# Value projection of a non-local block: high and low weights side by side in one 512-column matmul

## The chip, the cores and the metric

The kernel runs on one core of one Trainium2 chip. The metric is the time of one execution on the device in microseconds (us). Three runs of the kernel before gave 2000.42, 2006.67 and 2004.15 us, median 2004.15 us.

## The reference, cut to what matters

x has 2 images of 512 channels and 64 x 64 = 4096 positions. After a group normalisation, each image goes through a self-attention block, and the result is added to x:

```python
x = x + block(_gn(x), ...)
# block, for xf of shape (2, 512, 4096), TC = 256:
g_vec  = mean(softmax(xf, axis=2) * xf, axis=2)
kv_in  = concatenate([broadcast(g_vec), xf], axis=1)
q = proj(proj(xf, q_w1), q_w2)
k = proj(proj(kv_in, k_w1), k_w2)
v = proj(kv_in, v_w)                      # 256 x 4096
attn = softmax(einsum('bcn,bcm->bnm', q, k) * 256 ** -0.5)
out  = proj(einsum('bnm,bcm->bcn', attn, v), o_w)
```

proj is a matrix product over channels, a gain and an offset for each output channel, and a ReLU. The change touches v.

## The kernel before, in words

Every operand of a matrix product is split into a high part (rounded to fp32r) and a low part (what is left). A product is then three matmuls on TensorE (PE): high by high, high by low, low by high, added up in PSUM. Elementwise work is spread over VectorE (DVE), ScalarE (ACT) and GpSimd (POOL); SyncE (SP) issues the DMAs. Everything is written by hand, one program for each engine, with semaphores between them. START = 8 is an offset of counters that must not be zero.

One image goes through three stages.

1. Queries: 8 blocks of 512 positions, `q1` and `q2`.
2. Keys and values: 8 blocks of 512 positions. PE's program for a block is `values_k2` (four value tiles of 128 positions, `values`, then the second key projection) and then `k1` of the next block. This is the stage that the change touches, from about 148 to 256 us of the trace for the first image and from about 1123 to 1232 us for the second.
3. Attention: 32 tiles of 128 queries, each with scores against all keys, exponentials, a turn of the probabilities through DVE and DMA, and the product with the values (`context`, lines 872 to 887). This stage is most of the time.

In the second stage, a block goes like this. `k1` (lines 835 to 843) is 24 matmuls of 512 columns, 12 into each of two banks. It needs the split of the block's x, `x_hi` and `x_lo`: `pe.wait_ge(xl_ready, ... kv_half(b, blk, 1) + 1)`. Then `values` (lines 855 to 862) runs for u = 0 to 3. Here x is the stationary operand and the weights `w_hi`, `w_lo` are the moving one, since v is needed with positions in the partitions: for each of 4 chunks of 128 channels three matmuls of 256 columns, so 12 for a tile and 48 for a block. Tile u goes to bank 4 + u, columns 0 to 255. Then the second key projection, 12 matmuls of 512 columns, which needs `h_hi` and `h_lo`, what k1 gave after ReLU and split.

x_hi and x_lo have one buffer. So the x of the next block can be split only when the value tiles have read it: ACT copies half h of x to x_hi (`x_high_half`, line 577) once tiles 0 and 1 (h = 0) or 2 and 3 (h = 1) are done, and DVE computes x_lo of that half (`x_low_half`, line 1037). The order of DVE's work is written out in `kv_block` (lines 1092 to 1109):

```python
k1_high(b, blk)                 # h_hi
v_add(g, 0); v_high(g, blk, 0)  # value tiles 0 and 1
x_low_half(b, blk + 1, 0)
v_low(g, blk, 0)
v_add(g, 2)                     # value tiles 2 and 3
x_low_half(b, blk + 1, 1)
v_high(g, blk, 2); v_low(g, blk, 2)
split_k(b, blk, 0); split_k(b, blk, 1)
```

`v_add` (line 1074) reads two banks of PSUM at once, 2 x 256 columns, adds the offset `v_bias` and writes `v_tmp`. `v_high` (line 1082) and `v_low` (line 1086) apply the ReLU and split into `v_hl`. In the last block of an image there is no next x, and two `q_low` stand ahead of `v_add(g, 0)`.

When half h of x_lo is written, SP loads that half of the x after next (`load_next_x`, line 416), POOL normalises it (`normalise`, line 271, four instructions for a half) and then computes h_lo of the block (`h_low`, line 281).

Of the kernel before, what the change touches and what calls it, by code (L numbers as in the profile page):

```python
# [20 lines left out]
F32R = mybir.dt.float32r  # L21
ALU = mybir.AluOpType
# [3 lines left out]
P = 128  # L26
BATCH, C, HW, TC = 2, 512, 4096, 256
GROUP = 16
NC = C // P
# [3 lines left out]
TPB = BLK // P  # L33
# [17 lines left out]
WK1, WV, WK2 = 0, 4, 8  # L51
NWQ, NWKV = 6, 10
NW = NWQ + NWKV

RING_V, RING_S, RING_CTX = 4, 4, 2
# [10 lines left out]
def build(nc, x, w_proj, w_glob, w_out, affine, v_affine, ident_in, group_in, out):  # L66
    with ExitStack() as ctx:
        def sem(name):
            return ctx.enter_context(nc.semaphore(name))

        def sb(name, shape, dt=F32, stack=ctx):
            return stack.enter_context(nc.sbuf_tensor(name, shape, dt))
# [57 lines left out]
        with ExitStack() as region:  # L130
            x_blk = sb("x_blk", [P, NC, BLK], F32, region)
            x_hi = sb("x_hi", [P, NC, BLK], F32R, region)
            h_hi = sb("h_hi", [P, NO, BLK], F32R, region)
            x_lo = sb("x_lo", [P, NC, BLK], F32R, region)
            h_lo = sb("h_lo", [P, NO, BLK], F32R, region)
            w_hi = sb("w_hi", [P, NWKV, TC], F32R, region)
            w_lo = sb("w_lo", [P, NWKV, TC], F32R, region)
            lin = sb("lin", [P, 2 * NO, BLK], F32, region)
            v_tmp = sb("v_tmp", [P, 2, TC], F32, region)
            v_bias = sb("v_bias", [P, TC], F32, region)  # L140


        probs = sb("probs", [P, NCH + 1, CHUNK])
        with ExitStack() as region:
            sb("pt_raw_gap", [P, 3 * CHUNK], F32, region)
# [20 lines left out]
        ps = ctx.enter_context(nc.psum_tensor("ps", [P, 8, BLK], F32))  # L166
        S_BANK, CTX_BANK, CT_BANK, O_BANK, V_BANK = 0, 4, 6, 7, 4
# [23 lines left out]
        q1_ready, q2_ready, k1_ready, k2_ready = sem("q1_ready"), sem("q2_ready"), sem("k1_ready"), sem("k2_ready")  # L191
        q1_out, q2_out, k1_out, k2_out = sem("q1_out"), sem("q2_out"), sem("k1_out"), sem("k2_out")
        h_hi_done, h_split, k_hi_done, k_split = sem("h_hi_done"), sem("h_split"), sem("k_hi_done"), sem("k_split")
        v_ready, v_read, v_hi_done, v_split = (
            sem("v_ready"), sem("v_read"), sem("v_hi_done"), sem("v_split"))
        q_stored = sem("q_stored")
# [16 lines left out]
        def key_cols(j):  # L213
            return slice(j * BLK, (j + 1) * BLK)
# [592 lines left out]
        def _(pe):  # L807
            def three(out_ap, terms, done):

                n = len(terms)  # L810
                for k, (w, m) in enumerate(terms):
                    last = nc.tensor.matmul(out_ap, w, m, start=(k == 0), stop=(k == n - 1))  # L812
                last.then_inc(done, 1)
# [31 lines left out]
            def values_k2(b, blk):  # L845
                for u in range(TPB):
                    if u == 2:
                        pe.wait_ge(glob_done, b + 1)
                    values(b * NBLK + blk, u)
                pe.wait_ge(h_split, START + 2 * results(b, 0, 0) + NBLK * NO + blk * NO + NO)  # L850
                for oc in range(NO):
                    pe.wait_ge(k2_out, START + results(b, blk, oc) + 1 - NO)
                    linear(NO + oc, w_hi, w_lo, WK2, NO, oc, h_hi, h_lo, k2_ready)

            def values(g, u):
                pe.wait_ge(v_read, START + g * TPB + u + 1 - RING_V)
                cols = slice(u * P, (u + 1) * P)
                terms = []
                for c in range(NC):
                    terms += [(x_hi[:, c, cols], w_hi[:, WV + c]), (x_hi[:, c, cols], w_lo[:, WV + c]),  # L860
                              (x_lo[:, c, cols], w_hi[:, WV + c])]
                three(ps[:, V_BANK + u % RING_V, 0:TC], terms, v_ready)

            def score(t, slot, j):
                pe.wait_ge(scores_copied, START + t * NJ + j + 1 - RING_S)
# [156 lines left out]
        def _(dve):  # L1022
# [51 lines left out]
            def v_add(g, u):  # L1074
                n = g * TPB + u
                dve.wait_ge(v_ready, n + 2)
                dve.wait_ge(v_split, START + n)
                nc.vector.tensor_tensor(v_tmp[:], ps[:, V_BANK + u:V_BANK + u + 2, 0:TC],
                                        v_bias[:].rearrange("p (a c) -> p a c", a=1).broadcast_to([P, 2, TC]), ALU.add)\
                    .then_inc(v_read, 2)  # L1080

            def v_high(g, blk, u):
# [9 lines left out]
            def kv_block(b, blk, last):  # L1092
                g = b * NBLK + blk
                k1_high(b, blk)
                if last:
                    q_low(b * NT, 0)
                    q_low(b * NT + 1, 1)
                v_add(g, 0)
                v_high(g, blk, 0)
                if not last:  # L1100
                    x_low_half(b, blk + 1, 0)
                v_low(g, blk, 0)
                v_add(g, 2)
                if not last:
                    x_low_half(b, blk + 1, 1)
                v_high(g, blk, 2)
                v_low(g, blk, 2)
                split_k(b, blk, 0)
                split_k(b, blk, 1)
# [255 lines left out]
            for n in range(NBLK):  # L1365
                dve.wait_ge(img_in[n], 16)
                for c in range(NC):
                    last = nc.vector.bn_stats(bn_part[:, c, n], x_img[:, c, key_cols(n)])
# [58 lines left out]
```

## Time and profile before

| | |
|---|---|
| median of 3 runs | 2004.15 us |
| time of the profiled execution | 2003.63 us |
| its span in the trace | 2001.8 us |
| busy: PE | 1906.6 us, 95% |
| busy: PE weight load | 1618.6 us, 81% |
| busy: DVE | 1206.4 us, 60% |
| busy: ACT | 896.9 us, 45% |
| busy: POOL | 897.3 us, 45% |
| mean granted clock of PE | 0.986 of full speed |

The span is what the profiler recorded between the first and the last instruction; the execution takes 1.8 us more. PE here is the matmuls, and the weight loads (PEld) overlap them. A matmul's recorded time overlaps that of the next one, so the rate is read from the distance of two starts, not from a duration. L812 is the one line through which all projections and scores go; L1078 is `v_add`, L1040 `x_low_half`, L1084 `v_high`, L1089 `v_low`, L582 the copy to x_hi.

### The profile page before, as it was taken

Reading aid. Unit: us, or ns where it says so; the run is one execution under the profiler, and the core shown is the slowest. Engines: PE = TensorE matmul, PEld = TensorE weight load, DVE = VectorE, ACT = ScalarE, POOL = GpSimd, SP = SyncE. Lnnn points to the kernel's source line nnn. Section 1 sums busy time; section 2 is a strip of 40 time slices with the busy share of each in tenths; the row PEclk is TensorE's granted clock in tenths of the full one; section 3 lists DMA queues with packets and bytes.
Section 4 is the critical chain, followed back from the end, with each engine's and each line's share of the span. In section 5 each row is a group of like instructions: output and inputs, shape, how many; then the busy total and the mean of one; then the engine's idle time right before and its main releaser. Section 6 shows DMA issues by size and latency. Waiting matters only on the chain.

```text
span 2001.8 us, 31229 instructions
## 1 busy us (share of the span) xinstructions
PE 1906.6 (95%) x9656; PEld 1618.6 (81%) x9656; DVE 1206.4 (60%) x2244; ACT 896.9 (45%) x1283; POOL 897.3 (45%) x516
## 2 busy tenths in 40 slices
PE   1789999999999999999988899999999999999998
PEld 0678888888888888888867788888888888888886
DVE  8976666565556565655669666655554555555552
ACT  1654444444444444444457443444444443444343
POOL 0245534444444434444444462544445453444344
PEclk9889999999999999999989999999999999999999
DMA  6022234454544545455572221444545444444443
GB/s 239 32 74 73 68 96 115 132 125 132 130 132 119 141 100 141 113 142 125 134 267 79 84 63 52 119 109 121 123 118 133 111 118 105 121 105 120 121 118 102
DMA packets 223146, 232.74 MB, mean 116 GB/s; under 512 B 21504, under 2 KB 189696, under 8 KB 223104
## 3 DMA queue, kind: packets, MB, share of 16 engines
q1 hardware_dynamic: 223104, 232.23, 43.1%
q8 instruction: 21, 0.34, 0.1%
q14 instruction: 21, 0.17, 0.0%
HBM read 72.76 MB, written 25.17 MB: 49 GB/s over the span
## 4 chain that ended last, share of the span: by engine, by line
PE 84%; issue 6%; DVE 3%; POOL 2%; DMA 2%; SPq 1%; ACT 1%; POOLq 0%; DVEq 0%; ACTq 0%
PE ps L812 50%; PE ps L881 22%; PE ps L885 12%; POOL h_lo L285 1%; DMA x_img<-in_x_dram 1%; PE ps L895 1%; POOL w_lo L304 1%; SPq L445 1%; SPq L384 1%; DVE x_blk L1027 1%; DMA w_raw<-in_w_proj_dram 0%; DVE max_part L1362 0%; POOL pt_lo L311 0%; POOL w_raw L298 0%; DMA pt_raw<-turned_first 0%
## 5 line engine op out<-in xcount | busy, mean ns | idle before, releaser
L311 POOL TENSOR_TENSOR pt_lo<-pt_raw,pt_hi 128x1024 fp32r<-128x1024 f32 x256 | 619.6, 2436 | 780.2 <-ACT pt_hi L659 779.7
L1138 DVE TENSOR_SCALAR_CACHE_REDUCE probs<-ps 128x512 f32<-128x512 f32 x512 | 350.5, 690 | 507.4 <-PE ps L812 494.8
L881 PE MATMUL ps<-v_hl,pt_hi 128*128 128x512 f32 x2048 | 519.3, 395 | 1.1 <-ACT pt_hi L659 1.1
L881 PEld LDWEIGHTS ps<-v_hl,pt_hi 128*128 128x128 f32 x2048 | 369.1, 189 | 68.8 <-ACT pt_hi L659 1.5
L659 ACT CAST pt_hi<-pt_raw 128x1024 fp32r<-128x1024 f32 x256 | 267.3, 1044 | 329.3 <-DMA pt_raw<-probs 312.9
L812 PE MATMUL ps<-k_hi,q_hi 128*128 128x512 f32 x1024 | 399.3, 390 | 0.0
L812 PE MATMUL ps<-k_lo,q_hi 128*128 128x512 f32 x1024 | 398.9, 390 | 0.0
L812 PE MATMUL ps<-k_hi,q_lo 128*128 128x512 f32 x1024 | 398.7, 389 | 0.0
L1151 DVE STREAM_TRANSPOSE probs<-probs 128x1024 f32<-128x1024 f32 x248 | 308.9, 1245 | 112.3 <-ACT probs L651 99.3
L651 ACT ACTIVATE probs<-probs,neg_max 128x1024 f32<-128x1024 f32 x256 | 292.3, 1144 | 41.3 <-DVE neg_max L1163 41.3
L885 PEld LDWEIGHTS ps<-v_hl,pt_lo 128*128 128x128 f32 x2048 | 279.7, 191 | 22.6 <-POOL pt_lo L311 2.6
L885 PE MATMUL ps<-v_hl,pt_lo 128*128 128x256 f32 x2048 | 286.4, 283 | 1.1 <-POOL pt_lo L311 1.1
L812 PEld LDWEIGHTS ps<-k_hi,q_lo 128*128 128x128 f32 x1024 | 192.2, 188 | 40.3
L812 PEld LDWEIGHTS ps<-k_hi,q_hi 128*128 128x128 f32 x1024 | 192.4, 188 | 39.6 <-DVE probs L1138 0.8
L812 PEld LDWEIGHTS ps<-k_lo,q_hi 128*128 128x128 f32 x1024 | 192.4, 188 | 38.0
L673 ACT CAST ct_hi<-ps 128x256 fp32r<-128x256 f32 x64 | 23.8, 372 | 432.2 <-PE ps L895 432.2
L285 POOL TENSOR_TENSOR h_lo<-lin,h_hi 128x512 fp32r<-128x512 f32 x60 | 81.7, 1377 | 138.2 <-DVE h_hi L1047 105.8
L277 POOL TENSOR_SCALAR x_blk<-x_blk,neg_mean,rstd 128x256 f32<-128x256 f32 x112 | 77.4, 704 | 82.3 <-DMA x_blk<-in_x_dram 82.3
L268 POOL TENSOR_TENSOR y_out<-y_out,x_res 128x512 f32<-128x512 f32 x60 | 80.5, 1350 | 35.4 <-ACT y_out L680 35.4
L1189 DVE TENSOR_TENSOR q_lo<-q_raw,q_hi 128x256 fp32r<-128x256 f32 x64 | 72.7, 1138 | 9.1 <-ACT q_hi L645 9.1
L812 PE MATMUL ps<-w_hi,x_hi 128*128 128x256 f32 x256 | 72.7, 284 | 0.0
L1027 DVE TENSOR_SCALAR x_blk<-x_img,neg_mean,rstd 128x512 f32 (+1 forms) x72 | 72.1, 1061 | 0.8 <-issue 0.5
(133 smaller groups left out, 2196.6 us busy)
## 6 DMA issues: line engine op xcount, KB each, us to landing
pt_raw<-probs SPq DMA_DIRECT2D x1000, 128.0 KB, 2.7
x_res<-in_x_dram SPq DMA_DIRECT2D x96, 256.0 KB, 3.4
x_img<-in_x_dram SPq DMA_DIRECT2D x16, 1024.0 KB, 11.7
out_dram<-y_out SPq DMA_DIRECT2D x60, 256.0 KB, 2.5
x_blk<-in_x_dram SPq DMA_DIRECT2D x28, 512.0 KB, 3.8
q_scratch<-lin SPq DMA_DIRECT2D x32, 256.0 KB, 2.0
q_raw<-q_scratch SPq DMA_DIRECT2D x64, 128.0 KB, 2.5
pt_raw<-turned_first SPq DMA_DIRECT2D x24, 128.0 KB, 2.7
```

Of the source, the lines that this page charges most:

```text
L268: nc.gpsimd.tensor_tensor(row, row, x_res[:, co % 2], ALU.add)\
L277: last = nc.gpsimd.tensor_scalar(x_blk[:, c, cols], x_blk[:, c, cols], neg_mean[:, c:c + 1], rstd[:, c:c + 1], ALU.add, ALU.mult)
L285: nc.gpsimd.tensor_tensor(h_lo[:, oc], lin[:, oc], h_hi[:, oc].bitcast(F32), ALU.subtract)\
L311: nc.gpsimd.tensor_tensor(pt_lo[:, at].rearrange("p m (a j) -> p m a j", a=NQ), pt_raw[:, c].rearrange("p a m j -> p m a j"), pt_hi[:, at] ...
L651: nc.scalar.activation(probs[:, c + 1], probs[:, c + 1], ACT.Exp, bias=neg_max[:, parity:parity + 1], accum_out=row_sums[:, parity, c:c + ...
L659: nc.scalar.copy(pt_hi[:, place(c, last)].rearrange("p m (a j) -> p m a j", a=NQ), pt_raw[:, c].rearrange("p a m j -> p m a j")).then_inc( ...
L812: last = nc.tensor.matmul(out_ap, w, m, start=(k == 0), stop=(k == n - 1))
L881: nc.tensor.matmul(bank, pt_hi[:, at, k], v_hl[:, m], start=(m == 0), stop=False)
L885: last = nc.tensor.matmul(bank[:, 0:TC], pt_lo[:, at, k], v_hl[:, m, 0:TC], start=False, stop=(m == NT - 1))
L1027: last = nc.vector.tensor_scalar(x_blk[:, c], source(c), neg_mean[:, c:c + 1], rstd[:, c:c + 1], ALU.add, ALU.mult)
L1138: nc.vector.tensor_scalar(score_cols(j), ps[:, S_BANK + j % RING_S], SCALE, None, ALU.mult, ALU.max, accum_out=blk_max[:, j:j + 1]).then_i ...
L1151: nc.vector.transpose(probs[:, c].rearrange("p (r m j) -> p r m j", r=NQ, m=KT), probs[:, c + 1].rearrange("p (m r j) -> p r m j", r=NQ, m ...
```

## The change

The two halves of the split value weights come to lie in one tensor, `w_hl`, high and low one behind the other, with `w_hi` and `w_lo` as views of it. In `values`, the high part of x meets 256 columns of high and 256 columns of low weights in one matmul of 512 columns, into a whole bank: columns 0 to 255 hold high by high, columns 256 to 511 high by low. The low part of x meets the high weights in matmuls of 256 columns, added into columns 0 to 255. A tile is 4 matmuls of 512 columns and 4 of 256. `v_add` becomes two instructions: one adds v_bias to columns 256 to 511 of the two banks, the second adds columns 0 to 255 to that, behind a wait on the new semaphore `v_half`. Nothing else is different.

```diff
--- before.py
+++ after.py
@@ -133,13 +133,13 @@
             h_hi = sb("h_hi", [P, NO, BLK], F32R, region)
             x_lo = sb("x_lo", [P, NC, BLK], F32R, region)
             h_lo = sb("h_lo", [P, NO, BLK], F32R, region)
-            w_hi = sb("w_hi", [P, NWKV, TC], F32R, region)
-            w_lo = sb("w_lo", [P, NWKV, TC], F32R, region)
+            w_hl = sb("w_hl", [P, 2, NWKV, TC], F32R, region)
             lin = sb("lin", [P, 2 * NO, BLK], F32, region)
             v_tmp = sb("v_tmp", [P, 2, TC], F32, region)
             v_bias = sb("v_bias", [P, TC], F32, region)
 
 
+        w_hi, w_lo = w_hl[:, 0], w_hl[:, 1]
         probs = sb("probs", [P, NCH + 1, CHUNK])
         with ExitStack() as region:
             sb("pt_raw_gap", [P, 3 * CHUNK], F32, region)
@@ -191,6 +191,7 @@
         q1_ready, q2_ready, k1_ready, k2_ready = sem("q1_ready"), sem("q2_ready"), sem("k1_ready"), sem("k2_ready")
         q1_out, q2_out, k1_out, k2_out = sem("q1_out"), sem("q2_out"), sem("k1_out"), sem("k2_out")
         h_hi_done, h_split, k_hi_done, k_split = sem("h_hi_done"), sem("h_split"), sem("k_hi_done"), sem("k_split")
+        v_half = sem("v_half")
         v_ready, v_read, v_hi_done, v_split = (
             sem("v_ready"), sem("v_read"), sem("v_hi_done"), sem("v_split"))
         q_stored = sem("q_stored")
@@ -855,11 +856,13 @@
             def values(g, u):
                 pe.wait_ge(v_read, START + g * TPB + u + 1 - RING_V)
                 cols = slice(u * P, (u + 1) * P)
-                terms = []
+                bank = ps[:, V_BANK + u % RING_V]
                 for c in range(NC):
-                    terms += [(x_hi[:, c, cols], w_hi[:, WV + c]), (x_hi[:, c, cols], w_lo[:, WV + c]),
-                              (x_lo[:, c, cols], w_hi[:, WV + c])]
-                three(ps[:, V_BANK + u % RING_V, 0:TC], terms, v_ready)
+                    nc.tensor.matmul(bank, x_hi[:, c, cols], w_hl[:, :, WV + c], start=(c == 0), stop=False)
+                for c in range(NC):
+                    last = nc.tensor.matmul(bank[:, 0:TC], x_lo[:, c, cols], w_hi[:, WV + c], start=False,
+                                            stop=(c == NC - 1))
+                last.then_inc(v_ready, 1)
 
             def score(t, slot, j):
                 pe.wait_ge(scores_copied, START + t * NJ + j + 1 - RING_S)
@@ -1075,8 +1078,11 @@
                 n = g * TPB + u
                 dve.wait_ge(v_ready, n + 2)
                 dve.wait_ge(v_split, START + n)
-                nc.vector.tensor_tensor(v_tmp[:], ps[:, V_BANK + u:V_BANK + u + 2, 0:TC],
+                nc.vector.tensor_tensor(v_tmp[:], ps[:, V_BANK + u:V_BANK + u + 2, TC:2 * TC],
                                         v_bias[:].rearrange("p (a c) -> p a c", a=1).broadcast_to([P, 2, TC]), ALU.add)\
+                    .then_inc(v_half, 1)
+                dve.wait_ge(v_half, g * (TPB // 2) + u // 2 + 1)
+                nc.vector.tensor_tensor(v_tmp[:], v_tmp[:], ps[:, V_BANK + u:V_BANK + u + 2, 0:TC], ALU.add)\
                     .then_inc(v_read, 2)
 
             def v_high(g, blk, u):
```

## Rows read from the trace of the kernel before

**Rows 1.** The page: busy time of each engine.

```profile
PE 1906.6 (95%) x9656; PEld 1618.6 (81%) x9656; DVE 1206.4 (60%) x2244; ACT 896.9 (45%) x1283; POOL 897.3 (45%) x516
```

**Rows 2.** Chain that ended last, from 125 to 280 us: start, us, what.

```profile
157.29 109.51 PE ps L812 x636
```

**Rows 3.** Timeline of PE, one block: start, us, instruction.

```profile
171.38 0.49 PE L812 MATMUL ps<-x_hi,w_hi 128*128 128x512 f32 x1
171.71 0.39 PE L812 MATMUL ps<-x_hi,w_lo 128*128 128x512 f32 x1
...
176.95 0.28 PE L812 MATMUL ps<-w_hi,x_hi 128*128 128x256 f32 x1
...
179.70 0.28 PE L812 MATMUL ps<-w_hi,x_lo 128*128 128x256 f32 x1
...
185.45 0.48 PE L812 MATMUL ps<-x_hi,w_hi 128*128 128x512 f32 x1
```

**Rows 4.** Timeline of DVE, the same block.

```profile
180.18 0.69 DVE L1078 TENSOR_TENSOR v_tmp<-ps,v_bias 128x512 f32<-128x512 f32 x1 [1.79 <-PE ps L812]
181.03 0.59 DVE L1084 TENSOR_SCALAR v_hl<-v_tmp 128x512 f32 x1
181.54 1.21 DVE L1040 TENSOR_TENSOR x_lo<-x_blk,x_hi 128x1024 fp32r<-128x1024 f32 x1
...
183.49 0.69 DVE L1078 TENSOR_TENSOR v_tmp<-ps,v_bias 128x512 f32<-128x512 f32 x1
184.09 1.22 DVE L1040 TENSOR_TENSOR x_lo<-x_blk,x_hi 128x1024 fp32r<-128x1024 f32 x1
```

**Rows 5.** Timeline of DVE, three blocks later.

```profile
222.42 0.69 DVE L1078 TENSOR_TENSOR v_tmp<-ps,v_bias 128x512 f32<-128x512 f32 x1 [1.54 <-PE ps L812]
223.25 0.43 DVE L1084 TENSOR_SCALAR v_hl<-v_tmp 128x512 f32 x1
223.59 1.22 DVE L1040 TENSOR_TENSOR x_lo<-x_blk,x_hi 128x1024 fp32r<-128x1024 f32 x1
...
225.55 0.69 DVE L1078 TENSOR_TENSOR v_tmp<-ps,v_bias 128x512 f32<-128x512 f32 x1
226.28 1.22 DVE L1040 TENSOR_TENSOR x_lo<-x_blk,x_hi 128x1024 fp32r<-128x1024 f32 x1
```

**Rows 6.** Timeline of ACT, the block of rows 5.

```profile
225.19 1.05 ACT L582 CAST x_hi<-x_blk 128x1024 fp32r<-128x1024 f32 x1 [1.89 <-PE ps L812]
```

**Rows 7.** Timeline of PE, first matmul of k1, two blocks in a row.

```profile
227.68 0.44 PE L812 MATMUL ps<-x_hi,w_hi 128*128 128x512 f32 x1
...
241.72 0.44 PE L812 MATMUL ps<-x_hi,w_hi 128*128 128x512 f32 x1
```

**Rows 8.** Timeline of POOL, block 0 and the block of rows 4.

```profile
151.89 1.29 POOL L285 TENSOR_TENSOR h_lo<-lin,h_hi 128x512 fp32r<-128x512 f32 x1 [0.36 <-DVE h_hi L1058]
...
178.79 2.54 POOL L285 TENSOR_TENSOR h_lo<-lin,h_hi 128x512 fp32r<-128x512 f32 x2
```

**Rows 9.** Timeline of DVE, block 0 of the first image.

```profile
152.56 0.91 DVE L1084 TENSOR_SCALAR v_hl<-v_tmp 128x512 f32 x1 [0.15 <-DVE v_tmp L1078]
153.39 1.21 DVE L1040 TENSOR_TENSOR x_lo<-x_blk,x_hi 128x1024 fp32r<-128x1024 f32 x1
```

**Rows 10.** Timeline of DVE: third score bank copied, after the last block.

```profile
260.12 0.69 DVE L1138 TENSOR_SCALAR_CACHE_REDUCE probs<-ps 128x512 f32<-128x512 f32 x1 [0.44 <-PE ps L812]
```

**Rows 11.** Timeline of PE: first matmul of k1 in block 0.

```profile
157.29 0.49 PE L812 MATMUL ps<-x_hi,w_hi 128*128 128x512 f32 x1 [0.97 <-DVE x_lo L1040]
```

**Rows 12.** Windows: span, busy us (count) of PE, PEld, DVE, ACT, POOL; granted clock, DMA share, GB/s.

```profile
1053.00:1056.40 3.40, 1.84 (x8) 1.23 (x7) 3.25 (x4) 3.40 (x7) 0.92 (x1) 1.00 0.52 192
...
90.50:93.90 3.40, 3.13 (x7) 2.48 (x8) 3.40 (x5) 2.85 (x5) 2.85 (x3) 0.50 0.06 22
```

**Rows 13.** Timeline of PE in the query stage.

```profile
90.77 0.79 PE L812 MATMUL ps<-x_hi,wq_hi 128*128 128x512 f32 x1 [2.39 <-DVE x_lo L1034]
...
1055.20 0.49 PE L812 MATMUL ps<-x_hi_odd,wq_hi 128*128 128x512 f32 x1 [1.56 <-DVE x_lo_odd L1034]
```

## The prediction

> **What bounds the kernel now.** The page comes first: PE is busy for 95% of the span [rows 1]. That says that a saving on PE may count and that other engines have room on average, and no more. So the second view is the chain of waits over the stage that the change touches. From 157.29 us on it is one piece, 109.51 us of L812 in 636 matmuls [rows 2]: seven blocks of keys and values and the first scores, with PE never visibly waiting. A reader who stops here would expect DVE to have time for anything.
>
> The third view is the timeline of one block, PE beside DVE. A block is 14.07 us, from the first matmul of k1 to the next one's, 171.38 to 185.45. That first matmul needs x_lo of half 1. DVE writes it from 184.09 for 1.22 us [rows 4], so it ends at 185.31, and PE starts at 185.45. Its matmuls follow each other at (176.95 - 171.71) / 23 = 0.228 us; the first takes 0.33, from 171.38 to 171.71 [rows 3]. So PE is already late by about 0.1 us in a block: x_lo arrives just in time. DVE's path to it has hardly a hole from v_add(0) at 180.18, which starts when value tile 1 is done. **DVE's path from value tile 1 to x_lo is as long as what PE has left of the block**, though DVE idles 1.79 us ahead of v_add(0). That idle time lies before tile 1 is ready and can't be used.
>
> **PE's part of the change.** A tile is 12 matmuls of 256 columns now. Their distance is (179.70 - 176.95) / 23 = 0.120 us [rows 3], so 1.435 us. After, it is 4 of 512 columns at 0.228 and 4 of 256 at 0.120, 1.39 us: 0.045 us less a tile, 0.18 a block, 2.9 for all 64 tiles. The columns streamed are the same; what goes is the fixed part of four matmuls, since twice the columns cost 0.228 and not 0.240. The other bound is no saving at all. The Trainium skill, "TensorE: Matmul & The Clock Gate", section "Wait — 56ns, not 53.3ns?", has for back-to-back matmuls the columns over 2.4 GHz plus about 2.5 ns; these rows have 0.120 and 0.228, which is 13 ns over the columns. By the page a tile would gain 10 ns and the sum below would be about 1.3 us higher.
>
> **DVE's part.** 32 instructions are added, one for each pair of tiles. The form is v_add's, which takes 0.69 us [rows 4]. The second one waits for the first's result. The rows have that pattern: from v_add to v_high, which waits for v_tmp, it is 0.85 us [rows 4] and 0.83 [rows 5]. Where the next instruction needs nothing of it, as from v_add(2) at 183.49 to x_lo at 184.09, it is 0.60 [rows 4]. I take 0.83 for each added instruction, since it is followed by one that waits for it (v_high) or waits itself; the low end is 0.60, the high end 0.85. The Trainium skill, "VectorE: DVE Perf Modes", section "The DRAIN you can't avoid", says that a semaphore after each instruction in a chain of copies costs nothing extra. These rows disagree, 0.83 against 0.60, and by the page the sum below would be some 6 us lower.
>
> Both stand ahead of x_lo of half 1, 1.66 us. Queued behind the wait on v_half are v_high, both x_low_half, v_low and the k splits; who waits for x_lo is PE's k1, and SP's next load of x with POOL's normalise and h_low behind it. POOL now ends h_lo at 178.79 + 2.54 = 181.33 [rows 8], and PE needs it after the four tiles, at 176.95 + 48 x 0.120 = 182.7: 1.4 us of room. SP's first load goes out one added instruction earlier against the next k1, so that the room grows. Without it PE would wait ahead of the second key projection as well.
>
> **One block, worked out.** Some blocks run DVE a little faster than rows 4: with POOL's h_lo over before v_high, v_high takes 0.43 us and x_lo starts 0.34 behind it [rows 5], where with POOL at work it is 0.59 and 0.51 [rows 4, 8]. After the change v_high comes 0.83 later against PE and POOL is done, so I take rows 5 for all blocks. There, from v_add(0) to the next k1, it is 227.68 - 222.42 = 5.26 us [rows 5, 7]. Of this 0.13 is a wait for ACT's x_hi, which ends at 226.24 [rows 6], where DVE could have gone at 225.55 + 0.60; it vanishes. So, from k1 on:
> - k1: 5.57 us (176.95 - 171.38) [rows 3]
> - tiles 0 and 1 to their last matmul: 8 x 0.228 + 7 x 0.120 = 2.66
> - from that start to v_add(0): 180.18 - 179.70 = 0.48 [rows 3, 4]
> - DVE to k1 as now: 5.26 - 0.13 = 5.13
> - two added instructions: 1.66
>
> Sum 15.50 us against 14.07, and 14.04 in rows 7: +1.43 a block. PE's own work would be 5.57 + 4 x 1.39 + 12 x 0.228 = 13.9, so it waits 1.6 us in each, some 1.5 of it as recorded idle. Only tiles 0 and 1 help; what tiles 2 and 3 save is waited away. Six blocks of an image (1 to 6) have this form, 12 in all: +17.2 us.
>
> **Block 0** has PE already waiting for x_lo, 0.97 us [rows 11]. In it v_high overlaps POOL's h_lo, which ends at 151.89 + 1.29 = 153.18 [rows 8], starts at 152.56, takes 0.91 and lets x_lo start at 153.39 [rows 9]. After the change v_high starts at 152.56 + 0.83 = 153.39, clear of POOL, and x_lo at 153.73: 0.34 later, not 0.83. With the second pair, 1.17 us, twice 1.2: +2.4 us.
>
> **The last block** has no k1 behind it. PE gains its 0.18 us; DVE's delay meets DVE waiting for scores, 0.44 us at 260.12 [rows 10], and then nothing is left of it. Twice: -0.4 us. If that cover were gone, DVE's copies would hold the scores by up to 1.7 us.
>
> The new layout of the weights moves no byte and adds no instruction: nothing. The wait instructions are within the 0.83.
>
> **Sum:** 17.2 + 2.4 - 0.4 = +19.2 us, against the profiled execution's own 2003.63 us (2001.8 in the span): 2022.8. The median of the runs is 0.5 us higher, so I give 2023.4. That is 1.0% slower; about 0.3%, 6 us, can be told from no change.
>
> **The clock.** In the query stage PE idles 2.39 us ahead of 90.77 [rows 13] and is then at half clock, 0.50 from 90.5 on: 7 matmuls in 3.4 us [rows 12], where 15 would go, a loss of up to 1.6. An idle of 1.56 us ahead of 1055.20 [rows 13] brought none, the granted clock is 1.00 [rows 12]. The new wait in a block is about 1.5, below that; the one in block 0 would be 0.97 + 1.17 = 2.1, between the two.
>
> **The rivals.**
> 1. As forecast, but the clock falls after block 0's wait in one image or both, 1.6 us each: 2025 to 2026.6. For it: 2.1 is nearer to 2.39 than to 1.56. Against: it did not fall at 0.97 or 1.56. Chance 0.22.
> 2. The clock falls after the waits of other blocks too. In half of 12 blocks that is some 10 us more: 2033 or above. Against: 1.56 did nothing. Chance 0.05.
> 3. The added instruction costs 0.60, as the page's rule has it: 12 x (1.43 - 0.46) + 2 x (1.2 - 0.23) - 0.4 = 13.2, so 2017.3. Against: both v_high in rows 4 and 5 start 0.83 to 0.85 after their v_add. Chance 0.05.
> 4. The 512-column matmul, whose moving operand is now two pieces of 256 that lie apart, saves nothing: tiles 0 and 1 give back 0.09 a block, the last blocks 0.4, so 2025. Against: nothing but that no row shows such an operand. Chance 0.06.
> 5. **Not slower:** DVE's added work is covered. Place: x_lo of half 1 against k1. If PE had more than 1.66 us left after x_lo, only PE's 2.9 us would show: 2001.2, within 0.3%. It decides from a room of 1.66 us on; rows 3 and 4 show a room of minus 0.1. For it stands only DVE's idle 1.79 us before v_add(0), and DVE's 60%. Chance 0.04.
>
> The forecast has the rest, 0.58. The range takes in cases 1, 3 in part and 4, and the spread of the runs (2000.4 to 2006.7): 2016 to 2030. It leaves out cases 2 and 5. Faster by over 0.3% would need more than twice what PE can save: 0.01. Within 0.3%: case 5 and a little of case 3, 0.05. Slower: 0.94.
>
> **What would show it.** Right: PE waits for DVE's x_lo ahead of k1 in 14 blocks, about 1.5 us each and 2.1 in block 0; k1 to k1 is 15.5 us; the two adds start 0.83 us apart; x_lo of half 1 starts 0.6 us after the second add; a tile takes 1.39 us; the attention stage is as before. Wrong: PE's starts in this stage show no wait (case 5), the adds lie 0.6 apart (case 3), a granted clock of 0.50 between 160 and 250 us (cases 1 and 2), a tile of 1.43 us (case 4), or a new wait for h_lo ahead of the second key projection.

## The result, and the profile after

The changed kernel took 2022.37 us (median of 6 runs, 2017.96 to 2024.09) against 2004.52 us (6 runs, 2000.06 to 2006.67). The ratio is 1.0093, 95% interval 1.0082 to 1.0104. The medians differ by 17.9 us, the ratio stands for 18.6; 19.2 had been forecast. The profiled execution took 2022.47 us, 18.8 more than the one before, and its span is 2020.7 us, 18.9 more.

The page of the changed kernel, busy time and the chain by line:

```profile
PE 1907.8 (94%) x9400; PEld 1606.5 (80%) x9400; DVE 1222.7 (61%) x2276; ACT 896.4 (44%) x1283; POOL 903.7 (45%) x516
...
PE ps L813 43%; PE ps L884 22%; PE ps L888 11%; PE ps L861 2%; DMA x_img<-in_x_dram 1%; DVE x_lo L1043 1%; DVE v_tmp L1081 1%; SPq L446 1%; POOL h_lo L286 1%; PE ps L863 1%; SPq L385 1%; POOL w_hl L305 1%; PE ps L898 1%; DVE v_tmp L1085 1%; DVE v_hl L1095 0%
```

PE has 256 matmuls less (9400, [rows 1] has 9656), and DVE 32 instructions and 16.3 us more. The shares hardly move; the page alone would not tell where 19 us went. The chain does: x_lo, v_tmp and v_hl of DVE are on it now.

The waits of the changed kernel between 140 and 275 us (engine, line, what it waited for: us in total, times, longest):

```profile
PE ps L813 <- DVE x_lo L1043: 9.3, 7, 2.1
DVE v_tmp L1081 <- PE ps L863: 9.2, 6, 1.6
```

Seven waits of PE for x_lo in an image, 9.3 us, as many as forecast; those ahead of the k1 of blocks 2 to 7 are 1.2 us and not 1.5; before there was one of 0.97 [rows 11]. DVE still idles for PE too, ahead of the first add. The two wait for each other in turn: a chain that goes through both.

PE and DVE in one block of the changed kernel:

```profile
177.02 0.72 PE L813 MATMUL ps<-x_hi,w_hl 128*128 128x512 f32 x2 [1.20 <-DVE x_lo L1043]
...
182.60 1.07 PE L861 MATMUL ps<-w_hl,x_hi 128*128 128x512 f32 x4
183.51 0.64 PE L863 MATMUL ps<-w_hl,x_lo 128*128 128x256 f32 x4
183.98 1.09 PE L861 MATMUL ps<-w_hl,x_hi 128*128 128x512 f32 x4
...
185.38 1.09 PE L861 MATMUL ps<-w_hl,x_hi 128*128 128x512 f32 x4
...
192.32 0.72 PE L813 MATMUL ps<-x_hi,w_hl 128*128 128x512 f32 x2 [1.21 <-DVE x_lo L1043]
```

```profile
185.67 0.69 DVE L1081 TENSOR_TENSOR v_tmp<-ps,v_bias 128x512 f32<-128x512 f32 x1 [1.54 <-PE ps L863]
186.47 0.69 DVE L1085 TENSOR_TENSOR v_tmp<-v_tmp,ps 128x512 f32<-128x512 f32 x1
187.31 0.43 DVE L1090 TENSOR_SCALAR v_hl<-v_tmp 128x512 f32 x1 [0.15 <-DVE v_tmp L1085]
187.65 1.22 DVE L1043 TENSOR_TENSOR x_lo<-x_blk,x_hi 128x1024 fp32r<-128x1024 f32 x1
188.78 0.68 DVE L1095 SCALAR_TENSOR_TENSOR v_hl<-v_tmp,v_hl 128x512 f32 x1
189.57 0.69 DVE L1081 TENSOR_TENSOR v_tmp<-ps,v_bias 128x512 f32<-128x512 f32 x1
190.37 0.69 DVE L1085 TENSOR_TENSOR v_tmp<-v_tmp,ps 128x512 f32<-128x512 f32 x1
190.97 1.22 DVE L1043 TENSOR_TENSOR x_lo<-x_blk,x_hi 128x1024 fp32r<-128x1024 f32 x1
```

These answer to [rows 3] and [rows 4]. A block is 192.32 - 177.02 = 15.30 us, was 14.07. A tile is 185.38 - 183.98 = 1.40 us, was 1.44. The adds start 0.80 us apart, and after the second pair x_lo follows 0.60 later. From 185.67 to 192.32 there is no hole on DVE into which more could go.

**Where the time went.** For all runs below I read the stage of keys and values between two marks on DVE: the start of the second v_bias instruction, ahead of it, and the start of the first neg_max behind it (the row maximum of the first attention tile, negated). For the changed kernel, first image:

```profile
150.06 0.42 DVE L1335 TENSOR_TENSOR v_bias<-v_bias,vaff 128x256 f32<-128x256 f32 x1
```

and neg_max at 279.11: 129.05 us. The second image has 127.66. Before, it was 119.27 (148.30 to 267.57) and 119.13 (1123.90 to 1243.03). So 256.71 against 238.40: +18.3 of the span's +18.9 us. It divides so:
- Block 0, mark to first k1 of block 1: 160.13 - 150.06 = 10.07, was 157.29 - 148.30 = 8.99. +1.1 in each image, 2.2.
- Six blocks, k1 to k1: 93.26 us (160.13 to 253.39), was 84.43; +8.8 in the first image, and 91.84 against 84.29, +7.6 in the second. One block of the first image took 16.89 us; the others 15.3.
- Last block: 25.72 against 25.85, -0.1 each.

Outside the marks the two traces differ by +1.8, -1.3 and +0.1 us (ahead of the first stage, between the two, behind the second), 0.6 in sum. The value tiles do not run in these stretches, and pe_alone below differs from the kernel before by 3.5 us between the two stages alone: so the stage sums tell more than the whole times.

That one block of 16.89 is the clock. Window of the changed kernel (columns as in [rows 12]) and the PE row ahead of it:

```profile
160.10:163.50 3.40, 3.37 (x9) 2.68 (x10) 3.01 (x6) 0.00 (x0) 2.52 (x3) 0.57 0.54 160
```

```profile
160.13 0.84 PE L813 MATMUL ps<-x_hi,w_hl 128*128 128x512 f32 x2 [2.06 <-DVE x_lo L1043]
```

PE idled 2.06 us, then 9 matmuls ran in 3.4 us, most at half clock (0.57 on average), where 15 fit at full clock. It cost 16.89 - 15.3 = 1.6 us. In the second image a wait of 2.05 us in the same place brought no fall.

### The profile page after: what moved, and what is told of

It reads as the page before. It is cut to its first block, busy times and chain, and to the rows that moved or that the text cites. A ratio compares the mean times of both kernels' runs of the same rounds, so it can differ in the third digit from the quotient of the medians.

```text
span 2020.7 us, 30781 instructions
## 1 busy us (share of the span) xinstructions
PE 1907.8 (94%) x9400; PEld 1606.5 (80%) x9400; DVE 1222.7 (61%) x2276; ACT 896.4 (44%) x1283; POOL 903.7 (45%) x516
## 4 chain that ended last, share of the span: by engine, by line
PE 80%; issue 8%; DVE 4%; DMA 3%; POOL 2%; SPq 2%; ACT 1%; DVEq 0%; POOLq 0%; ACTq 0%
PE ps L813 43%; PE ps L884 22%; PE ps L888 11%; PE ps L861 2%; DMA x_img<-in_x_dram 1%; DVE x_lo L1043 1%; DVE v_tmp L1081 1%; SPq L446 1%; POOL h_lo L286 1%; PE ps L863 1%; SPq L385 1%; POOL w_hl L305 1%; PE ps L898 1%; DVE v_tmp L1085 1%; DVE v_hl L1095 0%
## 5 line engine op out<-in xcount | busy, mean ns | idle before, releaser
L888 PEld LDWEIGHTS ps<-v_hl,pt_lo 128*128 128x128 f32 x2048 | 279.8, 191 | 21.8 <-POOL pt_lo L312 2.1
L278 POOL TENSOR_SCALAR x_blk<-x_blk,neg_mean,rstd 128x256 f32<-128x256 f32 x112 | 82.1, 746 | 93.1 <-DMA x_blk<-in_x_dram 93.0
L813 PE MATMUL ps<-x_hi,w_hl 128*128 128x512 f32 x256 | 84.7, 413 | 26.9 <-DVE x_lo L1043 18.6
L813 PEld LDWEIGHTS ps<-x_hi,w_hl 128*128 128x128 f32 x256 | 49.5, 199 | 43.5 <-issue 24.4
```

The costliest lines, as they stand in the source:

```text
L278: last = nc.gpsimd.tensor_scalar(x_blk[:, c, cols], x_blk[:, c, cols], neg_mean[:, c:c + 1], rstd[:, c:c + 1], ALU.add, ALU.mult)
L888: last = nc.tensor.matmul(bank[:, 0:TC], pt_lo[:, at, k], v_hl[:, m, 0:TC], start=False, stop=(m == NT - 1))
```

## The experiments

Twelve more kernels ran. The stage sum is both images between the marks, in one execution; "block" is k1 to k1, blocks undisturbed by the clock. The ratio is that of the whole time, over all runs. The diffs below are shortened.

| kernel | stage sum, us | against before | block, us | ratio (95% interval) |
|---|---|---|---|---|
| before | 238.40 | | 14.07 | |
| changed | 256.71 | +18.3 | 15.3 | 1.0093 (1.0082, 1.0104) |
| pe_alone | 238.25 | -0.2 | 14.1 | 0.9989 (0.9980, 0.9998) |
| dve_alone | 259.77 | +21.4 | 15.39 | 1.0105 (1.0090, 1.0121) |
| no_wait_add | 251.41 | +13.0 | 15.0, 15.1 | 1.0060 (1.0046, 1.0073) |
| third_add | 293.35 | +55.0 | 16.75 | 1.0239 (1.0225, 1.0253) |
| after_reorder | 241.82 | +3.4 | 14.44 | 1.0008 (0.9999, 1.0017) |
| before_reorder | 237.55 | -0.9 | 14.1 | 0.9993 (0.9984, 1.0002) |
| after_both_moves | 241.29 | +2.9 | 14.3 to 14.6 | 1.0002 (0.9992, 1.0011) |
| before_both_moves | 237.03 | -1.4 | 14.04 | 0.9989 (0.9980, 0.9998) |
| pe_alone_act | 237.72 | -0.7 | 13.87 | 0.9994 (0.9985, 1.0003) |
| after_act | 260.22 | +21.8 | 15.3 | 1.0096 (1.0080, 1.0111) |
| after_moves_act | 236.69 | -1.7 | 13.87 | 0.9984 (0.9975, 0.9992) |
| before_moves_act | 238.90 | +0.5 | 14.05 | 1.0010 (1.0001, 1.0018) |

### The two halves of the change, each alone

```diff
 pe_alone (against the changed kernel)
-  tensor_tensor(v_tmp, ps[.., TC:2 * TC], v_bias, ADD).then_inc(v_half, 1)
-  dve.wait_ge(v_half, ..)
-  tensor_tensor(v_tmp, v_tmp, ps[.., 0:TC], ADD).then_inc(v_read, 2)
+  tensor_tensor(v_tmp, ps[.., 0:TC], v_bias, ADD).then_inc(v_read, 2)
```

> PE's half of the change alone: the 512-column matmuls, and VectorE reads columns 0 to 255 of a bank in one instruction, as before. High x by low weights is computed and left out of v. My theory (VectorE's path to x_lo decides, PE's saving is small): a block goes from 14.07 to PE's own 13.9 us, 12 times -0.2, last block -0.2 each, so -2 to -3 us, ratio 0.9985 to 0.999. Rival, the 512-column matmul with a moving operand in two pieces is dearer or saves nothing: no gain or a loss, ratio 1.000 or above. Rival, the added time of the change lies on PE: ratio near 1.009.

```diff
 dve_alone (against the changed kernel)
-  for c: matmul(bank, x_hi[c], w_hl[:, :, WV + c])
+  for c: matmul(bank[TC:2 * TC], x_hi[c], w_lo[WV + c])
+  for c: matmul(bank[0:TC], x_hi[c], w_hi[WV + c])
   for c: matmul(bank[0:TC], x_lo[c], w_hi[WV + c])
```

> VectorE's half of the change alone: 12 matmuls of 256 columns for a tile, as before, with high x by low weights going to columns 256 to 511, and two adds behind each other. v is complete. My theory: all of the loss stays and PE's small gain goes: +18 to +21 us against the kernel before, ratio 1.009 to 1.0105. Rival, VectorE's added work is hidden and the loss comes from PE's new form: ratio within 0.3% of 1.

DVE's half carries all of the loss, 1.0105. PE in dve_alone waits as in the changed kernel:

```profile
191.93 0.72 PE L813 MATMUL ps<-x_hi,w_hl 128*128 128x512 f32 x2 [1.15 <-DVE x_lo L1045]
```

Its block is 0.1 us longer than the changed kernel's, 15.39 to 15.3: that is the saving of tiles 0 and 1, the only part of PE's gain that the forecast let through in these blocks. Its stages are 3.1 us longer than the changed kernel's: 1.2 from this, 0.3 from the two last blocks, and the rest a second fall of the clock, for one block in each image took 16.97 and 17.03 us.

PE's half alone has a ratio within what I expected, by luck: the mechanism was not what I thought. Its two stages are 0.2 us shorter and not 2 to 3. Its profiled span is 3.1 us shorter, but that lies between the two stages, 852.82 us against 856.33, where the change does nothing. Its block stayed at 14.1 us (two of twelve took 13.92 and 13.98) and did not go to PE's own 13.9. DVE and POOL in it:

```profile
194.81 0.76 DVE L1087 TENSOR_SCALAR v_hl<-v_tmp 128x512 f32 x1
195.49 1.21 DVE L1043 TENSOR_TENSOR x_lo<-x_blk,x_hi 128x1024 fp32r<-128x1024 f32 x1
```

```profile
192.74 2.55 POOL L286 TENSOR_TENSOR h_lo<-lin,h_hi 128x512 fp32r<-128x512 f32 x2
```

Value tile 1 was ready earlier, but v_high took 0.76 us where it takes 0.43 undisturbed: it ended only after POOL's h_lo, at 192.74 + 2.55 = 195.29. What PE and DVE gained, v_high waited away.

### What an added instruction costs

In no_wait_add the wait is for the pair of tiles before; nothing waits between the two adds.

```diff
 no_wait_add (against the changed kernel)
-  tensor_tensor(v_tmp, ps[.., TC:2 * TC], v_bias, ADD).then_inc(v_half, 1)
-  dve.wait_ge(v_half, ..)
-  tensor_tensor(v_tmp, v_tmp, ps[.., 0:TC], ADD).then_inc(v_read, 2)
+  dve.wait_ge(v_half, ..)
+  tensor_tensor(v_side, ps[.., TC:2 * TC], v_bias, ADD).then_inc(v_half, 1)
+  tensor_tensor(v_tmp, ps[.., 0:TC], v_bias, ADD).then_inc(v_read, 2)
```

> The changed kernel with the second add made independent of the first: the first one writes a tile that nothing reads, the second adds v_bias to columns 0 to 255, and the wait between them is gone. Left out of v: high x by low weights. Same instructions, same sizes. Theory, the distance of the two adds has a part that is the dependence (0.80 us in the trace of the change, about 0.61 for independent neighbours): 2 times 0.19 us in 14 blocks, -4 to -6 us against the changed kernel, ratio to the kernel before 1.006 to 1.0075. Rival, a semaphore between two VectorE instructions costs nothing extra: ratio 1.009, and the adds still 0.8 us apart.

```profile
182.47 0.69 DVE L1083 TENSOR_TENSOR v_side<-ps,v_bias 128x512 f32<-128x512 f32 x1 [1.58 <-PE ps L864]
183.08 0.68 DVE L1086 TENSOR_TENSOR v_tmp<-ps,v_bias 128x512 f32<-128x512 f32 x1
```

The adds start 0.61 us apart and not 0.80; the two stages are 5.3 us shorter, of which 1.6 is the fall of the clock that it did not have. So a chain through v_tmp costs 0.19 us per link over an independent pair. A block has two such links, 0.38 us, but got shorter by 0.3 us in the first image and 0.2 in the second; where the rest went was not followed. The edit takes out the wait and the dependence together, so the runs do not tell which of the two costs the 0.19 us. The Trainium skill, "VectorE: DVE Perf Modes", section "The DRAIN you can't avoid", has measured for a chain of copies that a semaphore after each costs nothing extra; for this pair, with the wait and the dependence, the difference is 0.19 us.

```diff
 third_add (against the changed kernel)
-  tensor_tensor(v_tmp, v_tmp, ps[.., 0:TC], ADD).then_inc(v_read, 2)
+  tensor_tensor(v_tmp, v_tmp, ps[.., 0:TC], ADD).then_inc(v_third, 1)
+  dve.wait_ge(v_third, ..)
+  tensor_tensor(v_tmp, v_tmp, v_tmp, MAX).then_inc(v_read, 2)
```

> The changed kernel with a third instruction of the same size behind the two adds, v_tmp = max(v_tmp, v_tmp), with a wait of its own; v is unchanged. It is a second dose of what the change added. Theory, each instruction on the path to x_lo costs its distance: 2 times 0.8 us in 14 blocks, +22 us over the changed kernel, ratio 1.0205. PE then idles about 2.8 us ahead of k1, more than the 2.39 us that went before half clock in the query stage, so the clock may fall in every block as well, 1.6 us each: up to 1.030. Rival, VectorE has room and the first dose's loss was something else: ratio below 1.014.

A second dose brought +1.45 us a block (16.75 to 15.3), 20.3 in 14. In the last block of an image, where the forecast had hidden the first dose, another 1.65 us showed, 3.3 in two: that cover is used up. The rest of the 36.6 us over the changed kernel, 13, is the clock: in the first image the blocks 1 to 6 took 19.44, 18.32, 16.75, 16.74, 19.66 and 18.34 us. PE's rows ahead of the fourth and the fifth of these, and two windows from the latter (229.6 on, 233.0 on):

```profile
215.23 0.73 PE L813 MATMUL ps<-x_hi,w_hl 128*128 128x512 f32 x2 [2.65 <-DVE x_lo L1043]
...
231.97 1.22 PE L813 MATMUL ps<-x_hi,w_hl 128*128 128x512 f32 x2 [2.65 <-DVE x_lo L1043]
```

```profile
229.60:233.00 3.40, 1.03 (x3) 0.84 (x4) 3.15 (x5) 1.01 (x1) 1.00 (x2) 0.76 0.43 141
233.00:236.40 3.40, 3.40 (x9) 2.63 (x8) 2.34 (x5) 0.00 (x0) 3.40 (x4) 0.50 0.52 154
```

The same idle of 2.65 us went without a fall at 215.23 and with one at 231.97. So the second dose cost more than its wait: 36.6 us in the stages, of which 23.6 are delay and 13 are clock.

### Is it the order of the queue?

```diff
 after_reorder, before_reorder (the same edit on either kernel)
   v_low(g, blk, 0)
-  v_add(g, 2)
   x_low_half(b, blk + 1, 1)
+  v_add(g, 2)
   v_high(g, blk, 2)
```

> The changed kernel with x_low_half(1) moved ahead of v_add(2) in VectorE's program, nothing left out. My theory (the loss is the order of VectorE's queue, not its work): x_lo of half 1 then waits only for ScalarE's x_hi, 1.05 us after tile 3, and takes 1.22, less than the second key projection's 2.75, so that PE never waits ahead of k1: 13.9 us a block, block 0 without its wait, -4 to -6 us against the kernel before, ratio 0.997 to 0.998. Rival, VectorE has too much work for a block: the moved adds delay h_hi and POOL's h_lo, PE waits ahead of the second key projection, ratio 1.003 to 1.009.

> The kernel before with the same move, nothing left out. It is what the move is worth without the change. My theory: 0.1 us in each of 12 blocks and about 1 us in block 0 of each image: -2.5 to -3.5 us, ratio 0.998 to 0.999; the changed kernel with the move is then ahead of it by PE's saving alone, 64 tiles of 0.045 us, 2 to 3 us. Rival, the move does nothing since VectorE is not on the path: ratio 1.000.

The move took 15 of the 18.3 us back (1.6 of it the clock's), with the same instructions: so the place in DVE's queue made the loss. But the block was 14.44 us, not 13.9, and after_reorder at 1.0008 missed my range of 0.997 to 0.998. My rival had PE wait ahead of the second key projection; it did not. In after_reorder:

```profile
197.10 1.17 DVE L1090 TENSOR_SCALAR v_hl<-v_tmp 128x512 f32 x1
198.20 1.21 DVE L1043 TENSOR_TENSOR x_lo<-x_blk,x_hi 128x1024 fp32r<-128x1024 f32 x1
```

```profile
189.22 6.26 POOL L278 TENSOR_SCALAR x_blk<-x_blk,neg_mean,rstd 128x256 f32<-128x256 f32 x8 [5.66 <-DMA x_blk<-in_x_dram]
195.45 2.55 POOL L286 TENSOR_TENSOR h_lo<-lin,h_hi 128x512 fp32r<-128x512 f32 x2
```

v_high(0) takes 1.17 us and x_lo can start at 198.20, just past the end of h_lo at 198.00. x_lo of half 0 lets SP load the next half, POOL starts on it, and so on to h_lo: a closed loop. In the block before, x_lo of half 0 started at 183.76, 14.44 us earlier: the loop is as long as the block. before_reorder gained 0.9 us of stage where I expected 2.5 to 3.5; its v_high(0) takes 1.4 to 1.6 us in five blocks of the first image. The second theory is POOL's loop, and a second move was to open it:

```diff
 after_both_moves, before_both_moves (on top of the first move)
   v_add(g, 0)
-  v_high(g, blk, 0)
   x_low_half(b, blk + 1, 0)
+  v_high(g, blk, 0)
   v_low(g, blk, 0)
```

> The changed kernel with two moves in VectorE's program, nothing left out: x_low_half(0) ahead of v_high(0), and x_low_half(1) ahead of v_add(2). The run with the second move alone gave 1.0008, a block of 14.44 us and a v_high(0) stretched to 1.17 us until POOL's h_lo ended. My theory now: x_low_half(0), SP's load (4.1 us), POOL's normalise and h_lo (8.8 us) and the stretched v_high(0) ahead of the next x_low_half(0) are a closed loop of 14.44 us, and x_low_half(0) ahead of v_high(0) opens it: PE's own 13.9 us a block, ratio 0.997 to 0.998. Rival, VectorE's and POOL's work as such bound the block: it stays at 14.3 us or more, ratio 1.000 or above.

> The kernel before with the same two moves, nothing left out. Theory (closed loop through POOL opened, then PE bounds): a block of 14.05 us, PE's own, and block 0 without its 0.97 us of idle: ratio 0.998 to 0.9995, 2 to 3 us behind the changed kernel with the moves. Rival, PE's saving of the change is worth nothing in any order: the two come out equal, within 1 us.

That failed for the changed kernel: 14.3 to 14.6 us. The trace of after_both_moves shows why:

```profile
197.16 2.13 DVE L1043 TENSOR_TENSOR x_lo<-x_blk,x_hi 128x1024 fp32r<-128x1024 f32 x1
```

```profile
195.66 2.55 POOL L286 TENSOR_TENSOR h_lo<-lin,h_hi 128x512 fp32r<-128x512 f32 x2
```

Now x_lo itself is stretched, from 1.22 to 2.13 us, and ends at 199.29, 1.1 us after h_lo (198.21). The loop was not opened, since x_lo is held until h_lo ends as v_high was. The kernel before with both moves did reach 14.04 us, though x_lo is stretched there too (1.85 us), and it came out ahead of the changed kernel with the moves (stage sum 237.03 against 241.29), where I had it 2 to 3 us behind. Which instructions are held fits the Trainium skill, "VectorE: DVE Perf Modes", section "Two Vector instructions with no wait between them", by which an instruction with two SBUF inputs, or one in a two-port mode, reads through an SBUF interface that GpSimd shares. Here v_high (one SBUF input) and x_lo (two) were held; that v_high runs in such a mode no run shows. The second add, one input in SBUF and one in PSUM, was not held: in block 0 of the changed kernel it ran beside h_lo and took its 0.69 us.

```profile
154.27 0.69 DVE L1085 TENSOR_TENSOR v_tmp<-v_tmp,ps 128x512 f32<-128x512 f32 x1
```

```profile
153.65 1.30 POOL L286 TENSOR_TENSOR h_lo<-lin,h_hi 128x512 fp32r<-128x512 f32 x1 [0.37 <-DVE h_hi L1061]
```

### Relieving POOL

```diff
 after_moves_act, before_moves_act, after_act, pe_alone_act
 POOL, keys and values:
-  for h in range(2): normalise(b, blk + 1, h)
+  normalise(b, blk + 1, 0)
 ScalarE, finish_k1, between its two reads of k1:
+  act.wait_ge(x_in[1], ..)
+  for c: activation(x_blk[c, HALF:], x_blk[c, HALF:], Identity, bias=x_off[c], scale=rstd[c])
```

The first two have both moves as well; after_act and pe_alone_act have neither. VectorE also computes x_off, neg_mean times rstd, once for an image.

> The changed kernel with both moves, and the normalise of half 1 taken from POOL to ScalarE, between its two reads of k1 (x times rstd plus an offset, the same values but for rounding); nothing left out. With both moves alone a block was 14.3 to 14.6 us, and x_low_half(0) took 1.9 to 2.1 us, until POOL's h_lo ended. My theory: POOL, with 6.6 us of normalise and 2.55 of h_lo behind a load of 4 us, bounds the block there, and holds VectorE when both want SBUF; with 3 us less on POOL a block is PE's own 13.9 us, block 0 has no wait: ratio 0.997 to 0.998. Rival, VectorE's own 10 us of work in a block and its order bound it: ratio 1.000, a block above 14.2 us.

> The same on the kernel before. Theory: a block was already PE's own 14.04 to 14.08 us with the moves alone, so it stays: ratio 0.9985 to 0.9995, and the changed kernel with the same edits is 2 to 3 us faster, PE's whole saving. Rival, the changed form's saving stays hidden: both within 1 us.

> The changed kernel with its own order on VectorE, and only the normalise of half 1 taken from POOL to ScalarE. Theory, in the changed kernel the path of value tile 1, two adds, v_high, x_lo, v_low, two adds, x_lo bounds the block and POOL has room: it stays at 15.3 us, ratio 1.008 to 1.0095. Rival, POOL's load, made worse by the sharing with VectorE, is the cause of the change's loss: ratio 1.004 or less.

> PE's half of the change alone (one read of a bank by VectorE; high x by low weights left out of v), and the normalise of half 1 taken from POOL to ScalarE. PE's half alone kept a block at 14.07 us, though PE's own work fell to 13.9: v_high(0) took 0.7 us there, until POOL's h_lo ended. Theory, that closed loop through POOL paced it, and the kernel before too: now 13.9 to 14.0 us, ratio 0.9975 to 0.9985. Rival, VectorE's path alone paces it: unchanged, ratio 0.999.

In after_moves_act, x_lo of half 0 is back at 1.22 us, POOL having ended h_lo at 195.95, 1.2 us before it starts:

```profile
197.17 1.22 DVE L1050 TENSOR_TENSOR x_lo<-x_blk,x_hi 128x1024 fp32r<-128x1024 f32 x1
```

```profile
194.66 1.29 POOL L288 TENSOR_TENSOR h_lo<-lin,h_hi 128x512 fp32r<-128x512 f32 x1 [0.37 <-DVE h_hi L1068]
```

The block is 13.87 us, PE's own, as forecast, and the ratio 0.9984 (0.9975 to 0.9992), just outside my 0.997 to 0.998: the changed form, with three edits around it, is faster than the kernel before, by 0.16%, and before_moves_act is not (1.0010). Their blocks differ by 14.05 - 13.87 = 0.18 us, which is PE's saving in four tiles. pe_alone_act confirms that POOL's loop paced pe_alone: 13.87 us, its v_high 0.43. And after_act, with POOL relieved and DVE's order as in the change, stays at 15.3 us: what holds the changed kernel is DVE's path, not POOL.

The edit has a price that I had not counted: PE waits once in an image for h_lo in block 0, where I had forecast no wait at all. From the waits of after_moves_act:

```profile
PE ps L820 <- POOL h_lo L288: 1.0, 1, 1.0
```

pe_alone_act loses 1.0 us there in each image (9.96 from mark to k1, was 8.99) and so came out at 0.9994 and before_moves_act at 1.0010, both outside my ranges; after_act has it too (11.05 us to k1, was 10.07 in the changed kernel), and the clock fell in both its images; its 1.0096 is a touch above my 1.0095. Which of after_moves_act and before_both_moves is the fastest, these intervals don't tell (0.9984 and 0.9989).

## Why the prediction came out as it did

- **DVE's path to x_lo, not PE, decides:** shown. dve_alone has the loss, pe_alone has none, one move in the queue gives back 15 of 18.3 us.
- **+1.43 us a block, 17.2 in twelve:** mis-sized. It was 1.2, 14.8 us without the clock. Of the 0.2 us, 0.06 is the adds' distance (0.80, not 0.83), 0.07 the start of the first add after tile 1 (185.67 against a last matmul at 185.38 - 0.12, so 0.41 and not 0.48), and 0.08 is spread over the rest of DVE's path (6.65 us, forecast 6.79 with the 0.06 in it).
- **Block 0, +1.2 each:** 1.1. The v_high there was indeed clear of POOL afterwards, 0.43 us instead of 0.91.
- **Last block, -0.2 each:** -0.13.
- **PE's saving, 0.045 us a tile:** 1.44 to 1.40, and 0.18 in a block where nothing hides it. The rival that a moving operand in two pieces of 256 columns saves nothing is out. The first tiles gave 0.1 a block, as forecast; the rest was waited away.
- **Clock:** the 1.6 us of case 1 came in one image of the profiled run. So the sum, 14.8 + 2.2 - 0.3 + 1.6 = 18.3, is near to 19.2 in part by luck, because two errors met: blocks 2.4 us too dear, and a fall that the likeliest case did not have.
- **"PE is already late by about 0.1 us":** half of it, as far as the runs tell. The 0.1 was read from the first matmul of k1, 0.33 us to the next one where others have 0.228. In before_both_moves, where x_lo of half 1 ends at 186.43, the distance is still 0.28:

```profile
186.61 0.44 PE L812 MATMUL ps<-x_hi,w_hi 128*128 128x512 f32 x1
186.89 0.39 PE L812 MATMUL ps<-x_hi,w_lo 128*128 128x512 f32 x1
```

  So PE was late by about 0.05 us, and its own block is about 14.03 (12 blocks of before_both_moves take 14.02 to 14.08), where the kernel before had 14.02 to 14.09.
- **The step that failed** is how I read the kernel before. I wrote that DVE's path from tile 1 to x_lo is as long as what PE has left. That is true, but the path contained a wait for POOL that I took for a mere difference in speed (v_high 0.59 us beside POOL, 0.43 otherwise). In the kernel before, POOL after the x_lo of 181.54 [rows 4], and DVE in the next block:

```profile
186.95 5.96 POOL L277 TENSOR_SCALAR x_blk<-x_blk,neg_mean,rstd 128x256 f32<-128x256 f32 x8 [5.62 <-DMA x_blk<-in_x_dram]
192.88 2.54 POOL L285 TENSOR_TENSOR h_lo<-lin,h_hi 128x512 fp32r<-128x512 f32 x2
```

```profile
195.07 0.63 DVE L1084 TENSOR_SCALAR v_hl<-v_tmp 128x512 f32 x1
195.63 1.21 DVE L1040 TENSOR_TENSOR x_lo<-x_blk,x_hi 128x1024 fp32r<-128x1024 f32 x1
```

  h_lo ends at 195.42, v_high just after it, and x_lo starts at 195.63, 14.09 us after the last one: a loop that is closed. pe_alone and pe_alone_act show that with the shorter PE work it held a block at 14.1 us by itself; in the kernel before, PE's own 14.03 lies so near that the loop could not be told from it. It did not matter for the change, since two more instructions made DVE's own path the longer one. It mattered as soon as I tried to mend it: after_reorder, before_reorder and after_both_moves missed by it.

Not settled: what decides whether the clock falls after an idle of 2.0 to 2.65 us ahead of k1. It fell after block 0 in five of six images of the changed kernel, dve_alone and after_act (2.04 to 2.07 us), and in some of the blocks of third_add (2.65 us). Ahead of k1 it fell at no idle of 1.75 us or less.

## What to carry to other kernels

Before a saving on a busy engine is paid for with an instruction elsewhere, follow the buffer that the busy engine waits for back through the other engine's queue: an engine at 60% can have no room at all at the one place where it counts. If the instruction can stand behind the hand-over in that queue, it costs little; here the same work cost 18 us of the stage with both pairs of adds ahead of it (1.6 of them by the clock), and 3 with one pair moved behind. Where two paths are nearly of one length, shortening one shows the other, so read the next one before counting the gain.

## What the runs showed of the hardware that I had not expected

VectorE instructions of SBUF data were held until GpSimd's h_lo (two tensor_tensors, 2.55 us together) had ended: one of 0.43 us took 1.17 us in after_reorder and up to 1.6 in before_reorder, and one of 1.22 us took 2.13 in after_both_moves, while an add with one PSUM operand ran beside h_lo in its usual 0.69. GpSimd's own work stretched too: eight normalise instructions took 5.96 us at 186.95 in the kernel before, 6.26 in after_reorder and up to 6.66 in after_both_moves, with VectorE's adds and splits moved beside them; that this is the same sharing is argued, not shown.
